# Grouped-query attention: all keys and values projected ahead of the units, the causal mask fused into the row maximum

### Which function is being tuned?

```python
h = _rmsnorm(hidden_states, ln1_w)
q = (h @ Wq).reshape(B, S, NH, HD)          # NH = 32, HD = 128, S = 512, B = 2
k = (h @ Wk).reshape(B, S, KVH, HD)         # KVH = 4
v = (h @ Wv).reshape(B, S, KVH, HD)
q = _rope(q, pos)
k = _rope(k, pos)
k = jnp.repeat(k, rep, axis=2)              # rep = 8
v = jnp.repeat(v, rep, axis=2)
scores = jnp.einsum('bqhd,bkhd->bhqk', q, k) / jnp.sqrt(jnp.float32(HD))
scores = jnp.where(causal[None, None], scores, jnp.float32(-1000000000.0))
attn = jax.nn.softmax(scores, axis=-1)
o = jnp.einsum('bhqk,bkhd->bqhd', attn, v).reshape(B, S, NH * HD) @ Wo
x = resid + o
```

### Which lines change?

The projections of the keys and values of all four groups are made ahead of the units: eight key jobs and eight value tiles of 512 columns, with the values as split products like the keys. Two sets of temporaries serve the rotation there. The weights of keys, values and the first query heads are split beside the second norm. The units are unrolled and hold only the query projection. The mask product is gone; VectorE reads scores and a mask table, writes the negated masked scores back and keeps the minimum, and the exponential takes scale -1. Probability tiles are stored without the parts above the diagonal, which frees the space for the keys and values. One pair of rotation tables serves both queries and keys.

```diff
     def maximum(self, dve, u, par, t):
         dve.wait_ge(self.scored.sem, self.scored.at(4 * u + t + 1))
-        dve.tensor_reduce(self.negmax[:, 4 * par + t:4 * par + t + 1], self.S[t % 2][:, 0:self.used(t)], AX_X, ALU.max,
-                          negate=True).then_inc(self.maxed.sem, 1)
+        negmax, part = self.negmax[:, 4 * par + t:4 * par + t + 1], self.S[t % 2][:, 0:self.used(t)]
+        if self.below is not None:
+
+            dve.tensor_tensor_reduce(out=part, in0=part, in1=self.below[:, SEQ - self.used(t):SEQ], scale=-1.0,
+                                     scalar=BIG, op0=ALU.add, op1=ALU.min, accum_out=negmax).then_inc(self.maxed.sem, 1)
+        else:
+            dve.tensor_reduce(negmax, part, AX_X, ALU.max, negate=True).then_inc(self.maxed.sem, 1)
 
...
-        act.activation(self.prob[par][:, t, 0:self.used(t)], self.S[t % 2][:, 0:self.used(t)], ACT.Exp, bias=bias[:, n],
-                       accum_out=self.rowsum[:, n]).then_inc(self.exped.sem, 1)
+        act.activation(self.prob_part(par, t, 0, self.used(t)), self.S[t % 2][:, 0:self.used(t)], ACT.Exp, bias=bias[:, n],
+                       scale=1.0 if self.below is None else -1.0, accum_out=self.rowsum[:, n]).then_inc(self.exped.sem, 1)
...
+GQA_START = [("k", 0, 0), ("q", 0), ("v", 0), ("v", 1), ("q", 1), ("v", 2), ("k", 0, 1), ("v", 3), ("q", 2), ("v", 4),
+             ("k", 1, 0), ("v", 5), ("k", 1, 1), ("v", 6), ("k", 2, 0), ("v", 7), ("s", 0), ("k", 2, 1), ("s", 1),
+             ("k", 3, 0), ("s", 2), ("k", 3, 1), ("s", 3)]
+GQA_ROTATED = [j for j in GQA_START if j[0] in "kq"]
+GQA_KEYS = [j for j in GQA_ROTATED if j[0] == "k"]
...
+    def split_hi(self, act):
+        act.wait_ge(self.wk_in.sem, self.wk_in.at(16))
+        act.copy(self.wk_hi, self.wk_raw).then_inc(self.wk_hi_done.sem, 1)
+        self.split_wq_hi(act, 0)
+        act.wait_ge(self.wv_in.sem, self.wv_in.at(16))
+        act.copy(self.wv_hi, self.wv_raw).then_inc(self.wv_hi_done.sem, 1)
...
+    def split_lo(self, pool):
+        pool.wait_ge(self.wk_hi_done.sem, self.wk_hi_done.at(1))
+        pool.tensor_tensor(self.wk_lo, self.wk_raw, self.wk_hi.bitcast(F32), ALU.subtract).then_inc(self.wk_lo_done.sem, 1)
...
+        temps = [(spare[:, 0, :], spare[:, 1, :]), (first.prob[1][:, 0:SEQ], first.prob[1][:, SEQ:2 * SEQ])]
...
+        def rotate_pe(pe, job):
+            n = nth(job)
+            pe.wait_ge(x_read.sem, x_read.at(n - 2 if n < N_START else n))
+            if job[0] == "k":
+                pe.wait_ge(first.wk_lo_done.sem, first.wk_lo_done.at(1))
+                cols = slice(job[1] * P, (job[1] + 1) * P)
+                w = [(first.wk_hi[:, kt, cols], first.wk_lo[:, kt, cols]) for kt in range(KT)]
+                b = job[2]
+            else:
+                g, u = divmod(job[1], GQA_PER)
+                b, h = divmod(u, GQA_REP)
+                pe.wait_ge(wq_lo_done.sem, wq_lo_done.at(GQA_REP * g + h + 1))
+                w = [(first.wq_hi[:, h, kt, :], first.wq_lo[:, h, kt, :]) for kt in range(KT)]
+            toks = slice(b * SEQ, (b + 1) * SEQ)
             for kt in range(KT):
-                ins = split_product(pe, out[:, :], w[kt], (c.hT_hi[:, kt, toks], c.hT_lo[:, kt, toks]),
+                ins = split_product(pe, bank(n)[:, :], w[kt], (c.hT_hi[:, kt, toks], c.hT_lo[:, kt, toks]),
                                     kt == 0, kt == KT - 1)
             ins.then_inc(projected.sem, 1)
 
-        def job_act_read(act, job, g, before=False):
-            j, n = job_numbers(job, g, before)
-            out = bank(job, before)
-            if job[1] == "v":
-                act.wait_ge(projected.sem, projected.at(j + 1))
-                act.wait_ge(v_lo_done.sem, v_lo_done.at(n))
-                act.copy(vfull[:, :], out[:, :]).then_inc(x_read.sem, 1)
-                return
+        def rotate_cos(dve, job):
+            n = nth(job)
+            dve.wait_ge(projected.sem, projected.at(n + 1))
+            dve.wait_ge(full_done.sem, full_done.at(before(n) + 1))
+            dve.tensor_tensor(temp(n)[0], bank(n)[:, :], cos[:, :], ALU.mult).then_inc(cos_done.sem, 1)
...
+        def rotate_swap(act, job):
+            n = nth(job)
             act.wait_ge(cos_done.sem, cos_done.at(n + 1))
...
+            if before(n) >= 0:
+                wait_low(act, before(n))
+            act.copy(temp(n)[1][0:64, :], bank(n)[64:128, :])
+            act.copy(temp(n)[1][64:128, :], bank(n)[0:64, :]).then_inc(x_read.sem, 1)
...
+        def rotate_sin(pool, job):
+            n = nth(job)
+            pool.wait_ge(x_read.sem, x_read.at(n + 1))
+            pool.tensor_tensor(temp(n)[1], temp(n)[1], sin[:, :], ALU.mult).then_inc(sin_done.sem, 1)
...
+        def rotate_full(dve, job):
...
+            dve.tensor_tensor(temp(n)[1], temp(n)[0], temp(n)[1], ALU.add).then_inc(full_done.sem, 1)
...
+        def rotate_hi(act, job):
+            n = nth(job)
+            act.wait_ge(full_done.sem, full_done.at(n + 1))
+            if job[0] == "q":
+                act.wait_ge(a.scored.sem, a.scored.at(4 * (job[1] - 3)))
+            act.copy(place(job, True), temp(n)[1]).then_inc(r_hi_done.sem, 1)
+
+        def rotate_lo(eng, job):
+            n = nth(job)
+            eng.wait_ge(r_hi_done.sem, r_hi_done.at(n + 1))
+            eng.tensor_tensor(place(job, False), temp(n)[1], place(job, True).bitcast(F32), ALU.subtract
+                              ).then_inc((k_lo_done if job[0] == "k" else q_lo_done).sem, 1)
+
+        def v_bank(t):
+            return (*a.T, a.O)[t % 3]
+
+        def values_pe(pe, t):
+            pe.wait_ge(first.wv_lo_done.sem, first.wv_lo_done.at(1))
+            pe.wait_ge(v_lo_done.sem, v_lo_done.at(t - 2))
+            toks = slice(t * P, (t + 1) * P)
+            for kt in range(KT):
+                ins = split_product(pe, v_bank(t)[:, :], (c.hT_hi[:, kt, toks], c.hT_lo[:, kt, toks]),
+                                    (first.wv_hi[:, kt, :], first.wv_lo[:, kt, :]), kt == 0, kt == KT - 1)
+            ins.then_inc(v_projected.sem, 1)
+
+        def values_act(act, t):
+            act.wait_ge(v_projected.sem, v_projected.at(t + 1))
+            act.copy(v_hi[:, t, :], v_bank(t)[:, :]).then_inc(v_hi_done.sem, 1)
+
+        def values_dve(dve, t):
+            dve.wait_ge(v_hi_done.sem, v_hi_done.at(t + 1))
+            dve.tensor_tensor(v_lo[:, t, :], v_bank(t)[:, :], v_hi[:, t, :].bitcast(F32), ALU.subtract
+                              ).then_inc(v_lo_done.sem, 1)
...
-            a.scores(pe, 16 * gg + v, v % 2, t, (q_hi[v % 4][:, t * P:(t + 1) * P], q_lo[v % 4][:, t * P:(t + 1) * P]),
-                     (k_hi[:, b * SEQ:(b + 1) * SEQ], k_lo[:, b * SEQ:(b + 1) * SEQ]), (eye16[:, :], mask16[:, :]))
...
+            a.scores(pe, U, U % 2, t, (q_hi[U % 4][:, t * P:(t + 1) * P], q_lo[U % 4][:, t * P:(t + 1) * P]),
+                     (k_hi[:, g, b * SEQ:(b + 1) * SEQ], k_lo[:, g, b * SEQ:(b + 1) * SEQ]))
...
+                for job in GQA_START:
+                    if job[0] == "v":
+                        values_pe(pe, job[1])
+                    elif job[0] == "s":
+                        scores(pe, 0, job[1])
+                    else:
+                        rotate_pe(pe, job)
+
+                pe.wait_ge(v_lo_done.sem, v_lo_done.at(TILES))
                 pe.wait_ge(a.cleared.sem, a.cleared.at(4))
-                for job in FIRST[:-1]:
-                    job_pe(pe, job, 0, True)
-                for t in range(QT):
-                    scores(pe, 0, 0, t)
-                    if t == 1:
-                        job_pe(pe, FIRST[-1], 0, True)
-
-                def unit(pe, g, u, missing, last):
-
+                pe.wait_ge(k_lo_done.sem, k_lo_done.at(len(GQA_KEYS)))
+                for U in range(GQA_UNITS):
                     for t in range(QT):
-                        if u + 1 < GQA_UNITS or not last:
-                            scores(pe, g, u + 1, t)
-                        a.turn(pe, 16 * g + u, u % 2, t)
-                        if t == 0:
-                            for job in jobs_of(u, "A", last):
-                                job_pe(pe, job, g)
...
+    scale = np.float32(128.0 ** -0.25)
...
+        "below": np.concatenate([np.zeros((P, SEQ - P), np.float32), above], axis=1),
```

More of the change, by code:

```diff
@@ L24 @@
 THETA = 10000.0
+BIG = 3e38
+PROB_COLS = P * QT * (QT + 1) // 2
+PT_STEP = 384
+PT_COLS = PT_STEP * (QT - 1) + SEQ
 class Count:
@@ L896 @@
 GQA_REP = GQA_HEADS // GQA_KV
[L897 to L911, removed]
+GQA_PER = BATCH * GQA_REP
+GQA_UNITS = GQA_KV * GQA_PER
+GQA_COLS = GQA_KV * P
+GQA_START = [("k", 0, 0), ("q", 0), ("v", 0), ("v", 1), ("q", 1), ("v", 2), ("k", 0, 1), ("v", 3), ("q", 2), ("v", 4),
[3 more added lines that the diff above has]
+GQA_KEYS = [j for j in GQA_ROTATED if j[0] == "k"]
 class GqaFirst:
@@ L927, in __init__ @@
         self.tables, self.wk_in, self.wv_in = sem("tables"), sem("wk_in"), sem("wv_in")
[L928 to L932, removed]
```

(205 more changed lines are left out.)

440 lines of the change are left out of this document (121 added, 319 removed).

### What did one profiled run look like?

How to read it: one execution, slowest core, us unless ns; L and a number is a source line. 1 busy time by engine, 2 the same in 40 slices (tenths; PEclk the granted TensorE clock), 3 DMA queues, 4 the chain that set the end, 5 groups by cost and what they waited for, 6 DMA issues and landing times. The chain is left out here.

```text
span 2789.5 us, 53429 instructions
## 1 busy us (share of the span) xinstructions
PE 2492.5 (89%) x14664; PEld 2080.2 (75%) x14664; DVE 1888.9 (68%) x4001; ACT 1517.3 (54%) x3747; POOL 1313.9 (47%) x1354
## 2 busy tenths in 40 slices
PE   5999999589899999879996999869989899969998
PEld 2788888468778887668885676657877777858887
DVE  5788888567777777645555556657777777745555
ACT  2566666366667676533332545456767676723333
POOL 2666666256556575322323333245756566513332
PEclk8999999799999999989998798879999999979999
DMA  1000000100000000023331000000000000013332
GB/s 33 13 9 12 10 11 9 49 22 11 10 24 13 20 14 1 13 83 107 109 111 39 1 2 0 28 25 20 17 19 18 19 15 3 1 38 111 111 106 88
DMA packets 103927, 93.98 MB, mean 34 GB/s; under 512 B 12274, under 2 KB 93474, under 8 KB 103716
## 3 DMA queue, kind: packets, MB, share of 16 engines
q1 hardware_dynamic: 103716, 91.49, 10.6%
HBM read 90.14 MB, written 1.32 MB: 33 GB/s over the span
## 5 line engine op out<-in xcount | busy, mean ns | idle before, releaser
L273 POOL TENSOR_TENSOR f0g_prob<-f0g_prob,f0g_rinv 128x128 f32<-128x128 f32 (+3 forms) x256 | 218.2, 852 | 207.3 <-DVE f0g_rinv L266 207.2
L273 POOL TENSOR_TENSOR f1g_prob<-f1g_prob,f1g_rinv 128x128 f32<-128x128 f32 (+3 forms) x256 | 217.7, 850 | 207.7 <-DVE f1g_rinv L266 207.7
L260 ACT ACTIVATE f1g_prob<-f1g_S,f1g_negmax 128x128 f32<-128x128 f32 (+3 forms) x256 | 136.0, 531 | 135.3 <-DVE f1g_negmax L250 135.1
L260 ACT ACTIVATE f0g_prob<-f0g_S,f0g_negmax 128x128 f32<-128x128 f32 (+3 forms) x256 | 136.0, 531 | 135.1 <-DVE f0g_negmax L250 134.9
L1676 POOL TENSOR_TENSOR f1e_scaled<-f1e_gate,f1e_weight 128x512 f32<-128x512 f32 x66 | 85.1, 1290 | 240.2 <-ACT f1e_gate L1663 237.3
L1676 POOL TENSOR_TENSOR f0e_scaled<-f0e_gate,f0e_weight 128x512 f32<-128x512 f32 x66 | 85.1, 1290 | 240.1 <-ACT f0e_gate L1663 237.2
L273 POOL TENSOR_TENSOR a_prob<-a_prob,a_rinv 128x512 f32<-128x512 f32 x128 | 133.1, 1040 | 130.7 <-DVE a_rinv L266 127.9
L298 DVE TENSOR_TENSOR f1g_pt_lo<-f1g_T,f1g_pt_hi 128x128 fp32r<-128x128 f32 (+3 forms) x256 | 123.6, 483 | 65.8 <-ACT f1g_pt_hi L292 65.5
L298 DVE TENSOR_TENSOR f0g_pt_lo<-f0g_T,f0g_pt_hi 128x128 fp32r<-128x128 f32 (+3 forms) x256 | 123.6, 483 | 65.5 <-ACT f0g_pt_hi L292 65.2
L273 POOL TENSOR_TENSOR b_prob<-b_prob,b_rinv 128x128 f32<-128x128 f32 (+3 forms) x128 | 91.7, 719 | 136.0 <-DVE b_rinv L266 135.9
L292 ACT CAST f0g_pt_hi<-f0g_T 128x128 fp32r<-128x128 f32 (+3 forms) x256 | 109.7, 429 | 53.4 <-PE f0g_T L280 49.7
(11 more groups left out here) (425 smaller groups left out, 9753.6 us busy)
## 6 DMA issues: line engine op xcount, KB each, us to landing
f0e_weight<-w_table SPq DMA_DIRECT2D x33, 512.0 KB, 3.6
f1e_weight<-w_table SPq DMA_DIRECT2D x33, 512.0 KB, 3.6
f0g_wq_raw<-in_L_ffn_Wq SPq DMA_DIRECT2D x32, 128.0 KB, 2.3
f0g_wo_raw<-in_L_ffn_Wo SPq DMA_DIRECT2D x32, 128.0 KB, 2.1
f0m_raw<-in_L_ffn_Wg SPq DMA_DIRECT2D x32, 128.0 KB, 2.1
f0m_raw<-in_L_ffn_Wu SPq DMA_DIRECT2D x32, 128.0 KB, 2.2
f0m_raw<-in_L_ffn_Wd SPq DMA_DIRECT2D x32, 128.0 KB, 2.2
f1g_wq_raw<-in_L_ffn_Wq SPq DMA_DIRECT2D x32, 128.0 KB, 2.3
```

The costliest lines, as they stand in the source:

```text
L260: act.activation(self.prob[par][:, t, 0:self.used(t)], self.S[t % 2][:, 0:self.used(t)], ACT.Exp, bias=bias[:, n], accum_out=self.rowsum[: ...
L273: pool.tensor_tensor(part, part, self.rinv[:, n].broadcast_to([P, w]), ALU.mult).then_inc(self.normed.sem, 1)
```

### How long did it take before?

| | |
|---|---|
| measured, median of 3 | 2794.26 us |
| profiled execution, span | 2789.5 us |
| PE busy | 2492.5 us (89%), 14664 matmuls |
| DVE busy | 1888.9 us (68%) |
| ACT busy | 1517.3 us (54%) |
| POOL busy | 1313.9 us (47%) |
| first grouped-query block, first to last score product | 553.1 to 1158.8 us |

### Faster or slower?

Faster: a run takes 1.7% less time than it did.

The kernel takes 2745.65 us (median of 4 runs, 2745.56 to 2747.82) where the one before, run beside it, takes 2794.72 us: a ratio of 0.9829, 95% interval 0.9815 to 0.9843, 49.1 us less. Most of it shows in the profiled executions, 2789.5 us against 2743.8. The kernel before took 2791.78 to 2793.2 us beside the kernels of the experiments, so a difference of one of them from 2745.65 is certain to some 2 us; where it matters, the difference by the ratios stands beside it.

What follows compares the result with a forecast made beforehand. TensorE was taken to bound the grouped-query units. Per block, 48 us removed less 5 for the maximum and 20 for the start gives 23, two blocks 46, from 2794 to 2748 us, range 2718 to 2783.

Steps and rivals of the forecast that it cites:

- mask product to fused maximum, with its waits: Units of each block: 256 mask products off TensorE save some 17 us; VectorE's fused maximum costs nothing, or some 5 us.
- key and value jobs out of the units: Units of each block: seven value jobs leaving TensorE save some 18 us, seven key jobs some 13 us.
- start ahead of the units: Projections ahead of each block's units: eleven key and query jobs take 41 us against about 24 before; 17 to 20 given back.
- seven key jobs: Units of one block: 42 products starting some 0.23 us apart, with 3.8 us idle ahead, save some 13 us.
- The value jobs: Units of one block: seven jobs, 112 products overlapped to about 0.12 us, 5.5 us idle ahead, save some 18 us.
- a chain of swap copies, sine product and low part: Start of each block: each waits for the one before, some 3.8 us per key, 41 us for eleven jobs.
- the microsecond or two for the weight splits in the norm: Ahead of the square root: ScalarE's weight splits add a microsecond or two.
- The way to a slower kernel: Units: fused maximum costing twice the plain one adds 1.9 us VectorE per unit, over 9 us; about 2830 us; slower 0.09.

### Why was the prediction right, and which of its terms were not?

**Total, 2748 us predicted, 2745.65 measured.** The direction and the sum held, but the sum was carried by terms that miss in both directions. Per block it put the mask 19 us too low and the start 4, and it left 15 us of gain out for the jobs and 8 for the loop. That these cancel to some 2 us of the total is luck. Measured per block, with the start reaching up to the first transpose of the first unit, and the mask's term by the kernel with the mask product put back:

| term, us per block | predicted | measured |
|---|---|---|
| mask product to fused maximum, with its waits | -12 | +7 |
| key and value jobs out of the units | -31 | -46 |
| loop written out | 0 | -8.4 |
| start ahead of the units | +20 | +24 |

**Main cause: the key and value jobs left the units.** From the unrolled kernel before (2775.88 us) to the changed kernel with TensorE's mask product (2731.69) the time fell by 44.2 us of the whole 47 to 49. These two differ in where keys and values are projected, and in what came with it (weight splits in the norm, one pair of rotation tables, denser probability tiles; not tried apart). Plain units take 8.33 to 8.39 us in the first and 8.30 to 8.36 in the second, so that what came with it is worth little inside a plain unit. In one block the units fell from 592.6 to 546.6 us and the start grew from 26.7 to 50.0. Of the 46 us of the units 24.1 were TensorE's work (549.6 to 525.5 us busy) and 21.9 its idle time (43.0 to 21.1). The prediction had the work about right (some 22 of its 31 us); the term that was too small is the idle time, for which it put 9.3. It priced seven key jobs at 13 us, TensorE's turns and the wait just ahead of them. But a unit with a key job took 14.17 us and a plain one 8.50, or 9.6 with a flush: four of the seven cost 5.7 us each and three 4.6, 37 us in all. The key job shares one bank and one set of temporaries with the query jobs on both sides, so TensorE waits for ScalarE's swap copies (the two that exchange the halves for the rotation) ahead of the key's products and again ahead of the next query's. Timeline of TensorE before, around one key job:

```profile
589.86 0.50 PE L48 MATMUL f0g_X<-hT_hi,f0g_wk_hi 128*128 128x512 f32 x1 [0.75 <-ACT f0g_swapped L1056]
...
596.05 0.49 PE L48 MATMUL f0g_X<-hT_hi,f0g_wq_hi 128*128 128x512 f32 x1 [1.55 <-ACT f0g_swapped L1056]
...
602.30 0.50 PE L48 MATMUL f0g_S<-f0g_k_hi,f0g_q_hi 128*128 128x512 f32 x1 [0.88 <-ACT f0g_prob L260]
```

The three waits are 3.2 us and the six products of the key 1.5. The prediction counted the first of these waits and not the two behind it. The value jobs, priced at 18 us, cost some 14 (four of 1.9 us, three of 2.3).

**The mask: wrong in sign.** The step that failed is that taking 256 mask products of 0.07 us off TensorE shortens the units by 17 us per block while the fused maximum costs nothing, or 5 us. With the mask product put back into the changed kernel the time was 14.0 us lower, 2731.69 (12.3 by the ratios to the kernel before beside it); with the fused mask put into the unrolled kernel before, it was 10.5 us higher. TensorE did lose 0.27 us of work per unit, but its share of the units fell with it: busy 98% of a stretch of 480 us with the product back, 94% in the changed kernel, whose plain units take 8.45 us against 8.30 to 8.36. The fused operation itself takes 485 ns where the plain maximum took 484, as predicted; behind each stands a read of the accumulator of 0.13 to 0.14 us that the plain one did not have, 0.55 us of VectorE per unit, and the exponential waits for it (in one unit the read starts at 806.28 us and the exponential at 806.45). The Trainium skill, page "VectorE: DVE Perf Modes", section "Two Vector instructions with no wait between them", says that an operation which also writes its accumulator out is two instructions; this trace agrees, and shows 1270 VectorE instructions in the units where there were 1042. How tight that chain is was shown by putting the output's low part ahead of the maximum: a maximum 0.6 us later made plain units 0.5 to 0.7 us longer and the kernel 2807.84 us. That the accumulator read alone, and not the write back into the scores' bank, makes the loss was argued and not tried alone.

**The loop: left out.** The prediction gave the unrolling no term. With the loop of the kernel before written out, and nothing else changed, the time was 16.8 us lower: 0.12 us on each plain unit inside the loop, and 1.7 to 2.2 us at each of its two returns. The Trainium skill, page "Runtime: NRT & Kernel Launch", section "Instruction fetch mechanics", says that a taken branch breaks the sequential prefetch and can stall the fetch; the unit at the return, 9.53 us in place of 11.3, is in line with that; no run here parts the fetch from the rest of what a return does.

**The start: right mechanism, 24 us for 20.** The prediction had a chain of swap copies, sine product and low part, 3.8 us per job and 41 for eleven, against a TensorE that could go faster. The trace shows swap copies 3.9 us apart for key and query jobs alike, and making the low parts earlier on VectorE moved that to 3.2 us and the kernel to 2741.04. The prediction left query jobs no cheaper and gave no reason; in the trace their low part, on VectorE, stands behind the sum of the next job, so their chain is as long. The rest is at the end: TensorE stands still for 9.9 us, until 588.88 us, as its program waits for all eight keys ahead of the units and GpSimd makes the last low part until 588.68; what of this wait could be given up was not tried. Where the start ends is a choice, too. Up to the exponential of the first unit's third query tile, which the changed kernel makes inside the start, it grew by 15.8 us (24.9 to 40.7) and the units lost 39.7 (595.6 to 555.9), with the same sum. Of the microsecond or two for the weight splits in the norm little shows: the first projection starts at 537.5 us before and at 539.5 after, but at 537.5 again in the kernel with the earlier low parts, which has the same splits.

**The split of query weights: left out.** The changed kernel splits heads 4 to 7 in its first four units, and the load of each head stands in the queue behind that of an output weight which is only free a unit later. TensorE waits 10.1 us for them in one block. With those weights loaded and split in the start the kernel took 2731.61 us, 14.0 less (12.6 by the ratios). This cost is already taken off in the 46 us above.

**The way to a slower kernel** that the prediction named, a fused maximum of twice the length, did not come: 485 ns. Its price, VectorE at over 9 us per unit, was too high as well: it kept the key and value jobs' work on VectorE in the units (7.1 us per unit before, 452.45 over 64). The changed kernel has 6.6 (420.07 over 64), and 1.9 more would be some 8.5, about what a unit takes.

### What carries over to other kernels?

Price a job inside a pipelined loop by the length of the loop steps that hold it against those that don't, not by its instructions and the wait just ahead of it: here that is 5.7 us against 1.9. Before work is moved from the engine that is busiest to one that is busy three quarters of the time, look at what the second one's instruction adds behind it and who waits in order; here the fused maximum, with four accumulator reads of 0.14 us behind it, turned a stretch that TensorE filled to 98% into one that a chain over VectorE paces. And one part of a change may hide the loss of another: without its fused mask this one brought 12 to 14 us more.

### What did the runs show of the hardware that was not expected?

In this kernel a VectorE operation with two inputs in SBUF did not run beside a GpSimd operation that reads SBUF. The rotation's sum in the start takes 0.68 us at the least, and this one took as long as GpSimd's low part needed to end (timeline after):

```profile
568.34 1.26 POOL L1131 TENSOR_TENSOR f0g_k_lo<-f0g_prob,f0g_k_hi 128x512 fp32r<-128x512 f32 x1
568.41 1.74 DVE L1119 TENSOR_TENSOR hT<-hT 128x512 f32<-128x512 f32 x1 [1.46 <-POOL hT L1113]
```

The Trainium skill, page "SBUF — State Buffer", section "SBUF: two separate sides", says that the port pair that the two share is an exclusive lock held for a whole instruction; the trace agrees: 1.74 us is the 1.19 us that GpSimd's operation still had to run when the sum began, and 0.55 of its own. The eight normalising steps of the second norm, 2.19 us before, are 5.15 us after, beside GpSimd's weight splits.
